# Graph passes: the gather of a group waits for the group two back

### Which function is being tuned?

```python
xw = x @ W.T
deg_n = segment_sum(ones, src); deg_e = segment_sum(ones, he)
edge_feat = b_inv[:, None] * segment_sum(xw[src], he)      # b_inv = 1 / deg_e
out = d_inv[:, None] * segment_sum(edge_feat[he], src)     # d_inv = 1 / deg_n
return out + b
```

### What was edited?

A gather of group j (j >= 3) waited for the event of item j-3, except behind the one group where `opens_next` is false. Now the gather of every group j >= 2 waits for the event of item j-2. The buffers stay three.

```diff
             def gather(j):
-                if j >= R:
-                    wait_for_item(pool, at_g[j - R] if opens_next(j - R) else at_g[j - R + 1])
+                if j >= R - 1:
+                    wait_for_item(pool, at_g[j - R + 1])
                 if builds and j == FIRST_G:
                     wait_for_item(pool, at_d[LONG - 1])
                 for k in range(JT):
```

### Where does the old version spend its time?

How to read it: one execution, slowest core, us unless ns; L and a number is a source line. 1 busy time by engine, 2 the same in 40 slices (tenths; PEclk the granted TensorE clock), 3 DMA queues, 4 the chain that set the end, 5 groups by cost and what they waited for, 6 DMA issues and landing times. The chain is left out here.

```text
span 6571.8 us, 71039 instructions
## 1 busy us (share of the span) xinstructions
PE 4476.1 (68%) x19994; PEld 3555.2 (54%) x19994; DVE 2696.6 (41%) x6935; ACT 1515.0 (23%) x3308; POOL 3360.6 (51%) x3423
## 2 busy tenths in 40 slices
PE   2515667758888687786767779996266566666398
PEld 2413445546666566665555569994244444444287
DVE  7612333332222211114434432226466666666444
ACT  1002221113223222222222234333100000001243
POOL 4676666555455465546545401113566666662555
PEclk8756778878888798887878889997677777777599
DMA  7811224344444454446555512602544444443255
GB/s 268 255 28 56 64 77 123 107 164 139 129 128 141 141 162 146 145 142 195 168 152 168 169 65 73 171 0 66 166 112 116 114 118 117 116 116 116 94 91 88
DMA packets 524367, 822.30 MB, mean 125 GB/s; under 512 B 92586, under 2 KB 428835, under 8 KB 520523
## 3 DMA queue, kind: packets, MB, share of 16 engines
q0 software_dynamic: 158784, 367.62, 21.1%
q1 hardware_dynamic: 269235, 331.42, 16.2%
q10 hardware_dynamic: 96056, 120.04, 5.6%
HBM read 658.73 MB, written 198.82 MB: 130 GB/s over the span
## 5 line engine op out<-in xcount | busy, mean ns | idle before, releaser
L549 POOL DMA_INDIRECT acc<-table,ids x1296 | 1265.8, 977 | 1027.5 <-PE s_part L1077 620.1
L1112 PE MATMUL s_part<-both_halves,s_ring 128*128 128x512 f32 x3598 | 1026.6, 435 | 529.7 <-issue 352.3
L1094 PE MATMUL s_part<-acc 128*128 128x257 f32 x3456 | 997.8, 434 | 342.0 <-issue 154.6
L1112 PEld LDWEIGHTS s_part<-both_halves,s_ring 128*128 128x128 f32 x3598 | 746.1, 211 | 751.5 <-issue 422.7
L1987 POOL DMA_INDIRECT at_rows<-h_t,ids x832 | 812.8, 977 | 489.5 <-issue 247.0
L1094 PEld LDWEIGHTS s_part<-acc 128*128 128x128 f32 x3456 | 738.5, 219 | 523.7 <-issue 208.8
L759 DVE TENSOR_TENSOR acc<-acc 128x256 f32<-128x256 f32 x96 | 40.8, 425 | 1425.4 <-ACT acc L687 1119.0
L2392 PE MATMUL at_part<-at_rows,at_onehot 128*128 128x264 f32 x1664 | 608.1, 496 | 4.1 <-DVE at_onehot L2209 4.1
L652 ACT ACTIVATE s_ring<-acc 128x896 fp32r<-128x896 bf16 x514 | 455.0, 939 | 559.4 <-remote 244.0
L687 ACT ACTIVATE acc<-s_part 128x257 f32<-128x257 f32 (+1 forms) x312 | 138.8, 447 | 1889.0 <-remote 732.6
L549 POOL DMA_INDIRECT acc<-xn_d,ids x432 | 431.1, 998 | 258.9 <-issue 126.2
(11 more groups left out here) (424 smaller groups left out, 6778.0 us busy)
## 6 DMA issues: line engine op xcount, KB each, us to landing
acc<-counted SPq DMA_DIRECT2D x672, 224.0 KB
xs_d<-blank SPq DMA_DIRECT2D x38, 1032.0 KB
counted<-in_x ACTq DMA_DIRECT2D x24, 1568.0 KB
table<-acc ACTq DMA_DIRECT2D x214, 128.0 KB
acc<-table,ids POOLq DMA_INDIRECT x1299
both_halves<-table SPq DMA_DIRECT2D x21, 896.0 KB, 11.7
ex_x<-xs_d SPq DMA_DIRECT2D x60, 258.0 KB
at_rows<-h_t,ids POOLq DMA_INDIRECT x832
```

The source lines that it names most:

```text
L549: pool.indirect_dma_start(rows[:, j % R, k, 0:D], None, table[0:NP_, :], bass.IndirectOffsetOnAxis(cst["ids"][:, t:t + 1], 0)).then_inc(ro ...
L1094: ins = pe.matmul(part[i % 4][:, 0:D + 1], onehot[:, k % OG, t, :], rows[:, k % R, t, 0:D + 1], start=False, stop=(t == JT - 1))
L1112: ins = pe.matmul(part[i % 4][:], chunk(n)[:, b * P:(b + 1) * P].bitcast(F32R), both[:, c * BG + b].bitcast(F32R), start=(c == 0 and b == ...
```

### How fast was the old version?

| | us |
|---|---|
| time, median of 3 runs | 6545.01 |
| the profiled execution, its own time | 6573.46 |
| its span | 6571.8 |
| PE busy | 4476.1 (68%) |
| POOL busy | 3360.6 (51%) |
| DVE busy | 2696.6 (41%) |
| ACT busy | 1515.0 (23%) |
| gathers of s1 (L549, 432 transfers) start | 57.0 to 1359.5 |
| gathers of s2 to s4 (L549, 1296 transfers) start | 1389.6 to 3763.2 |
| mean granted TensorE clock | 0.812 |

### What was expected?

The prediction took TensorE, fed by the gathers, to bound most passes. Terms of 165 us for lost lead, less 60 us coming back, added 105 us to 6545 us: 6650 us, range 6580 to 6735.

### What happened to the run time?

The edit cost 0.95% of the run time.

The changed kernel takes 6617.03 us (median of 10 runs, 6584.74 to 6631.24); the kernel before took 6548.47 us beside it (10 runs, 6543.75 to 6579.29). The ratio is 1.0095, 95% interval 1.0075 to 1.0115: 0.95% slower, about 62 us by the ratio.

A forecast was written before the change was run, and what follows sets the result against it.

The forecast's parts named there:

- terms of 85 us for s2 to s4: In s2 to s4: 63 us for three groups in a row plus 22 us for the openings.
- A forced wait of 7 us for the third of three groups in a row: Three places in each of s2 to s4: TensorE waits 7 us for the third group's late-gathered rows; 63 us.
- The openings of s2 to s4: Start of s2 to s4: the fourth gather waits for the second group's event; 12 us in s2, 5 each after; 22 us.
- Four and five groups to a window in s1: In s1: third and fourth groups wait for later gathers, 5 to 10 us in each of seven periods; 50 us.
- The first 24 groups of s1: Start of s1: these groups lose lead against late landings of gathered rows; 30 us, put as a guess.
- 60 us given back: Over the kernel: 60 us off, as s4 waits for ScalarE anyway and TensorE's clock may be higher after idle time.
- slack on ScalarE in s4: In s4: the pass waits for ScalarE anyway, one reason for the 60 us taken off.

### Why was the prediction nearly right in size and wrong in where the time goes?

The forecast was 6650 us with a range of 6580 to 6735 us; measured were 6617 us. The direction held, and so did the range and the mechanism of most single waits. The sum was 165 us of forced waits less 60 us given back. That it came within 33 us is in part luck: terms of 85 us for s2 to s4 measured about 6, and the one called a guess measured more than it was given. The terms came out like this. (s1 to s4 are the four graph passes; a group is 8 x 128 rows that POOL gathers and TensorE sums, a window is a product of 49 matmuls for the sums of 128 targets.)

- **A forced wait of 7 us for the third of three groups in a row, nine places in s2 to s4, 63 us.** The waits came, 6.8 to 9.7 us each, 75 us together in the trace. They cost next to nothing: with the new wait in s2 to s4 alone the kernel took 6455.8 us against 6449.8 us (ratio 1.0010, interval 0.9998 to 1.0023). This is the step that failed, the size of what comes back. In s2 the window behind three groups took 30.5 us before, 12.8 us of it pauses between matmuls, at a mean granted TensorE clock of 0.72, and 12.8 us in all at 1.00 after, behind the wait. Over the six places with more work behind them the windows are 83 us shorter. Only the last group of a pass (8.3 to 9.7 us) is followed by a window that was at full speed anyway.
- **The openings of s2 to s4, five groups and the first window, 22 us.** (Times here are counted from the first group of the pass.) In s2 the fifth group ended 9.2 us later, as thought (12 us), but the first window behind it took 15.1 us and not 25.6 us, and its end was 1.3 us earlier than before. In s3 and s4 the fifth group was not late at all (0.7 and 3.6 us earlier). Nothing was left of the term.
- **Four and five groups to a window in s1, 50 us.** With the new wait in that part alone the third group behind a window waited 6.9 to 7.4 us, as forecast, but in the first of the seven periods it had waited as long before, and the kernel took 6473.7 us against 6449.8 us, about 24 us (by the interval 10 to 35 us). The term was twice too large; in the trace the windows again gave time back.
- **The first 24 groups of s1, 30 us, called a guess.** With the new wait there alone the kernel took 6489.0 us against 6449.8 us: 39 us (interval of the ratio 1.0040 to 1.0069). The reason given, late landings against less lead, was the right one, but this least-argued term is the largest part of the outcome.
- **60 us given back.** Terms of 165 us less a measured 62 to 69 us: about 100 us did not stay. By the measured parts it is the 85 us of s2 to s4 that came back almost whole. Of the reasons given for it, slack on ScalarE in s4 was not tried by any run.

The main cause of the measured outcome: in the first 24 groups of s1 gathered rows land 7 us (median) and up to 11 us after their gather, beside 24 transfers of 1.57 MB each that blank the tables of edge counts; with one group less of lead POOL must wait for landing and use of a group before the next gather but one. Its waits grow from 24.5 us to 55.0 us, and as the scatters stand behind the gathers in POOL's order, the first window starts 28 us later (507.0 against 479.0 us) and the first gather behind the scatters 37 us later (998.0 against 960.7 us). With 16 of the 24 blankings moved behind these groups, the new wait lengthens this stretch by 9.3 us in place of 28.4 us, and the kernel by 12 us in place of about 65 us. (Moving them also changed the later windows of s1, and the 12 us narrow the cost by more than the 39 us of these groups could, so only the stretch of the first 24 groups is a clean comparison.) The rest is the part of s1 with four groups to a window.

That the profile's end of a gather is not the landing is also what the Trainium skill says ("Perfetto Trace Analysis", the section "DMA Instruction — SWDGE (GPSIMD)": the reported end is that of generating the descriptors, not that of moving the data). The traces agree: in the changed kernel 9.9 us lay between the end of one gather and the first matmul on its rows, and 1.8 us in another where the other traffic was moved. On why other traffic delays it, the Trainium skill states in "DMA: Bandwidth & Descriptors", section "Queues, rings and completion order", that each transfer engine takes the queues it has work for in turn, packet by packet. The runs agree with it in so far as moving another queue's transfers shortened the landing; they do not show the order of packets.

What stays open: that the waits are given back is read from granted clocks and lengths of windows side by side, and from the missing cost of the new wait in s2 to s4; no run set the clock by itself. The granted clock is also not the whole of it, as most of what the slow windows lose is pauses between matmuls that the profile puts down to nothing. Some 8 to 12 us of the cost of the s1 part with four groups to a window are timed and not placed in its trace.

### What carries over to other kernels?

Before taking lead from a queue of gathers, compare the time that the gathers in between take (10 us for one group here) with landing plus use of a group (16.8 us in one case here), and take the landing from the stretch with the most other traffic, not from a quiet one: it was 1.9 us in the later part of s1 and 7.1 us (median) at its beginning, and that decided this case. Ask also what stands behind the gathers on the same engine, since a delay passes whole to it. A wait forced on a TensorE that runs long unbroken stretches may cost nothing, as the work behind it may run faster (12.8 us and not 30.5 us for a window here); a wait at the end of a pass had no such work behind it here, and nothing that could give it back.

### What did the runs show of the hardware?

- TensorE slowed on this single core in the middle of unbroken work, and in two ways. In s2 of the kernel before it worked without a pause from 1662.3 to 1685.5 us, at a granted clock of 1.00 from 1666.7 us on. Then, still at 1.00, came pauses of 0.3 to 1.5 us with no cause in the profile, and from 1690.5 to 1707.6 us the clock was at its lower level (0.50, 1.2 GHz of 2.4). The level alone does not explain the loss: in these 17.1 us single matmuls stood up to 2.9 us apart, and yet four in a row took 1.9 us at the same level. What held the others is not shown. Behind a wait of 7 us the same window had 1.00 throughout and took 12.8 us and not 30.5 us. Timeline of before:

```profile
1685.09 0.38 PE L1035 MATMUL s_psT<-ident,s_x 128*128 128x128 f32 x2
1686.94 0.63 PE L1112 MATMUL s_part<-both_halves,s_ring 128*128 128x512 f32 x2 [1.47 <-issue]
...
1693.35 0.58 PE L1112 MATMUL s_part<-both_halves,s_ring 128*128 128x512 f32 x1 [2.28 <-issue]
...
1703.15 1.86 PE L1112 MATMUL s_part<-both_halves,s_ring 128*128 128x512 f32 x4 [1.50 <-issue]
```

- Gathered rows landed 1.8 to 2.6 us after the gather's end at a transfer-engine share of 0.36 (170 to 338 us of the kernel with the old wait and 16 of the 24 blanking transfers moved; read where TensorE waited for the rows). In the kernel before the share there was 0.81, and the median landing over the first 24 groups 7.7 us. Lines of the two, in that order (the last three columns are granted clock, share of the transfer engines and GB/s):

```profile
170.00:338.00 168.00, 107.16 (x358) 82.83 (x356) 118.80 (x241) 13.65 (x44) 118.37 (x117) 0.79 0.36 102
```

```profile
170.00:340.00 170.00, 96.88 (x361) 77.88 (x359) 118.41 (x239) 14.04 (x45) 117.65 (x117) 0.75 0.81 249
```

- Moving the 16 blankings did not speed up the kernel before but slowed it by 0.83% (6521.3 against 6462.3 us), as they then met the windows of s1: the fifth window started 42.8 us after the fourth ended, where it had been 9.8 us.
